# Time-step columns of an input projection: from FP32 products to three products of halves, with the low half made earlier

## The chip, the cores and the metric

The kernel runs on one core of one Trainium2 chip. The metric is the device time of one execution, in microseconds; three executions were timed, and their median is the number that counts. A measurement of this kernel can tell a change of about 0.2% from none.

## The reference, cut to what matters

The program is one layer of a language model on 16 sequences of 256 tokens, width 256: an attention with the softmax over the queries, then a state-space mixer, then a mixture of eight experts of which each token takes two. The change lies in the mixer's input projection:

```python
h = (x - mu) / jnp.sqrt(var + 1e-05) * ln_w + ln_b
zxbcdt = h @ in_proj_w.T                      # 256 -> 1288
z = zxbcdt[..., :D_INNER]                     # 512 columns
xBC = zxbcdt[..., D_INNER:D_INNER + CONV_CH]  # 768 columns
dt = jax.nn.softplus(zxbcdt[..., -NHEADS:] + dt_bias)   # 8 columns, the time steps
...
Y = _ssd(xs * dt[..., None], dt * A, Bm, Cm)
```

## The kernel before, in words

**Halves.** The 4096 tokens are 16 batches of 256. Each batch goes through a front (attention, norm, input projection, convolution), a back (the mixer's state space and output projection) and a routing, and these three overlap: one "half" of the program works on the front of batch n, the back of batch n-1 and the routing of batch n-2, each engine in an order written out by hand (`half` in every engine's block; `p` is the parity of the front's batch, `q` that of the back's). There are sixteen halves with a front, of which the first has no back and the second no routing, then two that drain. After them come eight experts, which take the rest of the time.

**Precision by halves.** A float32 tile is split into a high part rounded to the type fp32r (`hT_hi`, `w_in_hi`) and the remainder (`hT_lo`, `w_in_lo`), and a product is made of three fp32r products, hi by hi, hi by lo and lo by hi: `project` (L1720 to L1729). The columns z and xBC are made so. The eight time-step columns are not: `project_dt` (L1731) multiplies the full `hT` by a copy `w_dt` of the weights' last columns, in FP32. Each of its products has 128 rows of `hT` as the operand that is loaded into TensorE (the stationary one), and 8 columns of weights that pass through; there are two chunks of 128 tokens and two halves of the width, so four products a half. In the trace an FP32 product shows as two weight loads and two matmuls, an fp32r product as one of each.

**Around the change, engine by engine.**

- ScalarE writes `hT_hi` and then the full `hT` (`mixer_input`, L815), and signals `hT_ready`.
- VectorE's order here is `first_y` (a sum and a gating product for the first chunk of y; signals TensorE's transposes), `carried_y` (L1290, the part of y that the carried state gives), `split_hT` (L1174, makes `hT_lo`; signals `hT_split`), `second_y` (three steps, the first on the result of `carried_y`), `dt_in` (adds the bias to the time steps), then the routing's slots, `embedded`, the convolutions with the softplus woven in (`conv`), the second norm (`residual`), and in the next half `query_max`, `mask_scores`, `scale_v`.
- TensorE's order here is `own_chunk`, `choices_before`, `to_yT` of the first chunk (transposes, L1656), `project_dt` (L1736), `project_channels` 0 (L1727, twelve products; waits for `hT_split`), `to_xT` (transposes for the next batch), `project_channels` 1, `to_yT` of the second chunk, `project_channels` 2, `project_out` (L1870). The next half begins with `query_side` (L1686), `project_z` twice (L1727), `scores` (L1702), `state_inputs`, `x_to_rows`, `values` (L1693), two `segment_sums` (L1796; the second waits for `mask_scores`), `attend` (L1711; waits for `scale_v`) and so on to `route` (L1891).
- GpSimd makes the weights' halves in the first half: two casts (L564), the copy `w_dt` (L565), one low half, and the other low half after the first norm's roots.

In `half` of VectorE, ahead of the change:

```python
if b:
    first_y(b, q)
    carried_y(b, q, bank[q][2])
if f:
    split_hT(f, p)
if b:
    second_y(b, q)
if f:
    dt_in(f, p)
```

Of the kernel before, what the change touches and what calls it, by code (L numbers as in the profile page):

```python
# [13 lines left out]
P = 128  # L14
# [101 lines left out]
def lm_block(nc, tokens, emb, w_qT, w_kT, w_v, pos_encT, ln_w, ln_b, in_wT, conv_w, conv_b, dt_bias, A_log,  # L116
# [4 lines left out]
    KD = DM // P  # L121
# [3 lines left out]
    DI = out_wT.shape[0]  # L125
    NH = dt_bias.shape[1]
# [3 lines left out]
    CC = DI + 2 * NS  # L130
# [16 lines left out]
    with ExitStack() as ctx:  # L147
        def sb(name, shape, dt=F32, c=ctx):
            return c.enter_context(nc.sbuf_tensor(name, shape, dt))
# [24 lines left out]
        w_in = staged[:, 0:W_IN].rearrange("p (k n) -> p k n", k=KD)  # L174
# [3 lines left out]
        fb = lambda name, shape, dt=F32: sb(name, shape, dt, first)  # L178
# [10 lines left out]
        wv = fb("wv", [P, KD, DM])  # L189
        w_in_hi = fb("w_in_hi", [P, KD, in_wT.shape[1]], F32R)  # L190
        w_in_lo = fb("w_in_lo", [P, KD, in_wT.shape[1]], F32R)
        w_dt = fb("w_dt", [P, KD, NH])
        posT = fb("posT", [P, KD, L])
        hn = pair("hn", [P, KD, DM])
        hT = [t[:, :, :] for t in hn]
# [31 lines left out]
        def shared(later, *sooner):  # L227

            with ExitStack() as own:
# [74 lines left out]
        bank = [[ctx.enter_context(nc.psum_tensor(f"bank{p}{i}", [P, 512], F32)) for i in range(4)]  # L304
                for p in range(2)]
# [95 lines left out]
        def bc(ap, shape):  # L401
            return ap.to_broadcast(shape)
# [111 lines left out]
        def _(pool):  # L514
            g = nc.gpsimd
# [46 lines left out]
            for k in range(KD):  # L562
                pool.wait_ge(s_win[k], 16)
                g.tensor_copy(w_in_hi[:, k, :], w_in[:, k, :]).then_inc(w_in_split, 1)  # L564
            g.tensor_copy(w_dt[:, :, :], w_in[:, :, DI + CC:])  # L565

            def low_half(k):

# [493 lines left out]
        def _(dve):  # L1062
# [5 lines left out]
            def heads(t):  # L1068
                return t.rearrange("p (h d) -> p h d", h=NH)
# [66 lines left out]
            def half(p, f, b, t, nf, final=False):  # L1136
# [37 lines left out]
                def split_hT(r, p):  # L1174
                    dve.wait_ge(hT_ready[p], hT_ready.now(r, p))
                    vc.tensor_tensor(hT_lo[p][:, :, :], hT[p][:, :, :], hT_hi[p][:, :, :].bitcast(F32), ALU.subtract)\
                        .then_inc(hT_split[p], 1)
# [99 lines left out]
                def gated(r, p, c, last):  # L1277

                    dve.wait_ge(sz_ready[p], sz_ready.now(r, p, c + 1))
                    back.wait(last)  # L1280
                    vc.tensor_tensor(y[p][:, c, :], y[p][:, c, :], sz[p][:, c, :], ALU.mult).then_inc(y_ready[p], 1)

                def first_y(r, p):

                    dve.wait_ge(yd_psum[p], yd_psum.now(r, p, 1))
                    dve.wait_ge(skip_ready[p], skip_ready.now(r, p, 1))
                    own = back.mark(vc.tensor_tensor(y[p][:, 0, :], bank[p][YD_BANK[0]][:, :], xs[p][:, 0, :], ALU.add))
                    gated(r, p, 0, own)

                def carried_y(r, p, src):  # L1290

                    dve.wait_ge(yo_psum[p], yo_psum.now(r, p))
                    carried_y.last = back.mark(vc.tensor_tensor(heads(y[p][:, 1, :]), heads(src[:, :]),
                                                                bc(ea[p][:, :].unsqueeze(2), [P, NH, HD]), ALU.mult))

                def second_y(r, p):

                    back.wait(carried_y.last)
                    dve.wait_ge(skip_ready[p], skip_ready.now(r, p, 2))
                    back.mark(vc.tensor_tensor(y[p][:, 1, :], y[p][:, 1, :], xs[p][:, 1, :], ALU.add))  # L1300
                    back.wait()
                    dve.wait_ge(yd_psum[p], yd_psum.now(r, p))
                    own = back.mark(vc.tensor_tensor(y[p][:, 1, :], bank[p][YD_BANK[1]][:, :], y[p][:, 1, :], ALU.add))
                    gated(r, p, 1, own)
# [138 lines left out]
                q = 1 - p  # L1443
                if b and not f:
# [17 lines left out]
                    for k in range(KD):  # L1462
                        dve.wait_ge(first_high, k + 1)
                        ins = vc.tensor_tensor(xe_lo[0][:, k, :], x_bank[k][:, :], xe_hi[0][:, k, :].bitcast(F32),
                                               ALU.subtract)
# [46 lines left out]
                    router_top(t, p)  # L1512
                if b:
                    first_y(b, q)
                    carried_y(b, q, bank[q][2])
                if f:
                    split_hT(f, p)
                if b:
                    second_y(b, q)
                if f:  # L1520
                    dt_in(f, p)
# [26 lines left out]
                if t:  # L1548
                    routing.close()

            run_batches(vc.Fori, half, PAIRS)

            def low_weights(n, q, w, done):
# [83 lines left out]
        def _(pe):  # L1637
            te = nc.tensor
# [9 lines left out]
            for m in range(KD):  # L1648
                for k in range(KD):
                    ins = te.matmul(bank[0][0][:, m * DM:(m + 1) * DM], wqk_in[:, 0, k, m * P:(m + 1) * P],  # L1650
                                    wqk_in[:, 1, k, :], start=(k == 0), stop=(k == KD - 1))
            ins.then_inc(s_wqk, 1)

            def transposes(p, b, srcs):
                for n, src in enumerate(srcs):
                    ins = te.transpose(bank[p][b][:, n * P:(n + 1) * P], src, ident[:, :])  # L1656
                return ins
# [22 lines left out]
            def half(p, f, b, t, nf, final=False):  # L1680
# [39 lines left out]
                def project(p, dst, transposed, k, tokens_, columns, first_, last_):  # L1720


                    h_hi_, h_lo_ = (t[:, k, tokens_] for t in (hT_hi[p], hT_lo[p]))
                    w_hi_, w_lo_ = (t[:, k, columns] for t in (w_in_hi, w_in_lo))
                    pairs_ = ((h_hi_, w_hi_), (h_hi_, w_lo_), (h_lo_, w_hi_))
                    for n, (h_, w_) in enumerate(pairs_):
                        ins = te.matmul(dst, *((w_, h_) if transposed else (h_, w_)), start=first_ and n == 0,  # L1727
                                        stop=last_ and n == 2)
                    return ins  # L1729

                def project_dt(r, p):  # L1731
                    pe.wait_ge(w_in_split, 2 * KD)
                    pe.wait_ge(hT_ready[p], hT_ready.now(r, p))
                    for c in range(KD):
                        for k in range(KD):
                            ins = te.matmul(bank[p][1][:, c * NH:(c + 1) * NH], hT[p][:, k, c * P:(c + 1) * P],  # L1736
                                            w_dt[:, k, :], start=(k == 0), stop=(k == KD - 1))
                    ins.then_inc(dt_psum[p], 1)

                def project_channels(r, p, i):  # L1740

                    if i == 0:
                        pe.wait_ge(hT_split[p], hT_split.now(r, p))
                    if i == 0 and t:
                        pe.wait_ge(v2T_ready[p], v2T_ready.now(t, p))
                    if i == 1:
                        pe.wait_ge(hu_ready[p], hu_ready.now(r, p))
                    if i == 2 and t:
                        pe.wait_ge(pos_taken[p], pos_taken.now(t, p))
                    for h in range(2):  # L1750
                        m = 2 * GROUPS[i] + h
                        for k in range(KD):
                            ins = project(p, bank[p][XBC_BANK[i]][:, h * L:(h + 1) * L], True, k, slice(0, L),
                                          slice(DI + m * P, DI + (m + 1) * P), k == 0, k == KD - 1)
                    ins.then_inc(xbc_psum[p], 1)
# [169 lines left out]
                q = 1 - p  # L1925
                if b and not f:
# [18 lines left out]
                    for k in range(KD):  # L1945
                        ins = transposes(1, k, [xe[0][:, j, k * P:(k + 1) * P] for j in range(4)])
# [75 lines left out]
                if f:  # L2022
                    project_dt(f, p)
                    project_channels(f, p, 0)
# [4 lines left out]
                if f:  # L2029
                    project_channels(f, p, 1)  # L2030
                if b:
                    to_yT(b, q, 1)
                if f:
                    project_channels(f, p, 2)
# [104 lines left out]
```

## Time and profile before

| | |
|---|---|
| Median of three runs | 905.13 us (904.98 to 906.41) |
| Profiled execution, its own time | 905.44 us |
| Its span, first to last instruction | 903.7 us |
| Mean granted TensorE clock | 1.00 of full speed |
| TensorE matmul, busy | 886.7 us |
| VectorE, busy | 631.9 us |
| ScalarE, busy | 530.4 us |
| GpSimd, busy | 507.2 us |

The span is what the rows of the trace cover; the execution's time is 1.74 us more. All times in rows are microseconds from the first instruction. "PE" is TensorE's matmul, "PEld" its weight load, "DVE" VectorE, "ACT" ScalarE, "POOL" GpSimd. The chain of waits follows the work that ended last back from the end: each of its pieces begins where the one before released it. In the timeline an instruction's start and length are its own, and on VectorE an independent successor may start before its predecessor's recorded end. A bracket at the end of a timeline row is idle time of the engine before it and what ended that.

### The profile page before, as it was taken

The page shows a single profiled execution, that of the slowest core. Times are in us where ns is not written, and L with a number is a line of the kernel's source. Part 1 is how long each engine was busy: PE and PEld are TensorE (multiplying, and loading weights), DVE is VectorE, ACT ScalarE, POOL GpSimd, SP SyncE. Part 2 cuts the span into 40 slices and gives each one's busy share as a digit, 9 for nine tenths or more (in the row PEclk, how much of TensorE's full clock was granted, in tenths as well). Part 3 has the DMA queues.
Part 4 walks back from the last instruction along what each step waited for, and adds up shares of the span by engine and source line. Part 5 has one row for each costly group of instructions (what it writes and reads, how often), then busy time and mean ns, then how long its engine had stood idle before and what let it go on. Part 6 is the DMA issues. An engine that isn't in the chain of part 4 may idle for free.

```text
span 903.7 us, 17534 instructions
## 1 busy us (share of the span) xinstructions
PE 886.7 (98%) x5705; PEld 785.4 (87%) x5705; DVE 631.9 (70%) x1708; ACT 530.4 (59%) x1106; POOL 507.2 (56%) x491
## 2 busy tenths in 40 slices
PE   8999999999999999999999998999999999999998
PEld 7888898888888888888888887899999999999997
DVE  2587889889888988898898864636464646464633
ACT  1677777677777777777777755344444444444433
POOL 5657877877888788778766352232233232323343
PEclk9999999999999999999999999999999999999999
DMA  7940111010001000000000116434343434332221
GB/s 214 325 163 13 36 48 32 20 42 23 24 12 26 13 23 13 26 14 20 17 4 13 48 31 215 118 72 117 71 113 74 110 75 103 79 85 53 24 59 47
DMA packets 49381, 59.11 MB, mean 65 GB/s; under 512 B 6288, under 2 KB 44667, under 8 KB 49344
## 3 DMA queue, kind: packets, MB, share of 16 engines
q1 hardware_dynamic: 35904, 42.14, 14.4%
q0 software_dynamic: 13440, 16.50, 10.7%
q8 instruction: 20, 0.33, 0.1%
q14 instruction: 17, 0.14, 0.0%
HBM read 33.62 MB, written 30.67 MB: 71 GB/s over the span
## 4 chain that ended last, share of the span: by engine, by line
PE 82%; DVE 4%; DMA 4%; SPq 3%; issue 3%; ACT 2%; POOL 1%; another core or an unknown queue 0%; DVEq 0%; POOLq 0%; ACTq 0%
PE bank L1666 12%; PE bank L1665 12%; PE bank L1667 12%; PE bank L1727 10%; PE bank L1870 5%; PE bank L1656 5%; PE bank L1838 4%; PE bank L1796 3%; PE bank L1711 3%; SPq L448 3%; DMA w_raw<-w 3%; PE bank L1693 2%; PE bank L1702 2%; PE bank L1686 2%; PE bank L2055 1%
## 5 line engine op out<-in xcount | busy, mean ns | idle before, releaser
L726 POOL DMA_INDIRECT out<-ye,tok_slot x56 | 95.7, 1710 | 229.8 <-DMA out<-ye,tok_slot 125.8
L920 ACT ACTIVATE hf<-bank 128x512 f32<-128x512 f32 x128 | 79.4, 620 | 184.0 <-PE bank L1667 181.4
L1114 DVE TENSOR_TENSOR h_lo<-hf,h_hi 128x512 fp32r<-128x512 f32 x128 | 88.6, 693 | 100.9 <-ACT h_hi L921 98.5
L1232 DVE SCALAR_TENSOR_TENSOR xc<-bank,cw,xc 128x253 f32<-128x253 f32 (+2 forms) x288 | 128.3, 470 | 1.7 <-ACT xc L836 0.2
L1665 PE MATMUL bank<-xe_hi,w_hi 128*128 128x512 f32 x256 | 101.0, 394 | 1.5 <-ACT h_hi L921 1.2
L1666 PE MATMUL bank<-xe_lo,w_hi 128*128 128x512 f32 x256 | 100.5, 393 | 0.0
L1667 PE MATMUL bank<-xe_hi,w_lo 128*128 128x512 f32 x256 | 100.4, 392 | 0.0
L663 POOL DMA_INDIRECT slots_dram<-rows,slot x64 | 64.6, 1010 | 52.6 <-DVE slot L1393 26.3
L921 ACT ACTIVATE h_hi<-bank 128x512 fp32r<-128x512 f32 x128 | 79.6, 622 | 0.0
L1665 PE MATMUL bank<-first_w_hi,h_hi 128*128 128x256 f32 x256 | 72.8, 284 | 2.5 <-DVE h_lo L1114 2.5
L1665 PE MATMUL bank<-w_hi,h_hi 128*128 128x256 f32 x256 | 73.0, 285 | 0.0
L1666 PE MATMUL bank<-w_lo,h_hi 128*128 128x256 f32 x256 | 72.4, 283 | 0.0
L1667 PE MATMUL bank<-w_hi,h_lo 128*128 128x256 f32 x256 | 72.4, 283 | 0.0
L1666 PE MATMUL bank<-first_w_lo,h_hi 128*128 128x256 f32 x256 | 71.4, 279 | 0.0
L1667 PE MATMUL bank<-first_w_hi,h_lo 128*128 128x256 f32 x256 | 71.4, 279 | 0.0
L1838 PEld LDWEIGHTS bank<-xdt,seg 128*128 128x128 f32 x480 | 57.1, 192 | 15.8 <-issue 15.8
L1606 DVE TENSOR_SCALAR ye<-bank,w_slot 128x256 f32<-128x256 f32 x58 | 28.0, 483 | 57.6 <-PE bank L1667 56.7
L605 POOL TENSOR_TENSOR seg_hi<-tri,a_hi 128x1024 fp32r<-128x1024 f32 x31 | 58.7, 1893 | 5.5 <-DVE a_lo L1217 5.5
L1665 PEld LDWEIGHTS bank<-xe_hi,w_hi 128*128 128x128 f32 x256 | 48.1, 188 | 12.8 <-ACT h_hi L921 2.2
L605 POOL TENSOR_TENSOR seg_lo<-tri,a_lo 128x1024 fp32r<-128x1024 f32 x31 | 58.6, 1889 | 0.0
L1727 PE MATMUL bank<-hT_hi,w_in_hi 128*128 128x256 f32 x192 | 58.2, 303 | 0.1
L1870 PE MATMUL bank<-w_out,yT 128*128 128x256 f32 x256 | 58.2, 379 | 0.0
(266 smaller groups left out, 2624.1 us busy)
## 6 DMA issues: line engine op xcount, KB each, us to landing
w_raw<-w SPq DMA_DIRECT2D x16, 1024.0 KB
slots_dram<-zero_row SPq DMA_DIRECT2D x1, 8320.0 KB, 29.7
xe<-slots_dram SPq DMA_DIRECT2D x16, 520.0 KB, 4.6
out<-hb SPq DMA_DIRECT2D x16, 256.0 KB, 2.1
w_raw<-in_wT SPq DMA_DIRECT2D x2, 644.0 KB, 5.9
out<-zero_row SPq DMA_DIRECT2D x1, 1024.0 KB, 32.0
slots_dram<-rows,slot POOLq DMA_INDIRECT x64
out<-ye,tok_slot POOLq DMA_INDIRECT x64
```

Of the source, the lines that this page charges most:

```text
L605: ins = g.tensor_tensor(part[p][:, c, :, :], bc(tri[:, :].unsqueeze(1), [P, NH, P]), bc(a_part[p][:, c, :].unsqueeze(2).bitcast(F32), [P, ...
L726: g.indirect_dma_start(out, bass.IndirectOffsetOnAxis(ap=tok_slot[q][:, j:j + 1], axis=0), ye[q][:, j, :], None, compute_op=ALU.add).then_ ...
L920: sc.activation(hf[m % 2][:, :], h_bank[i % H_BANKS][:, :], ACT.Gelu_apprx_tanh).then_inc(hf_ready, 1)
L921: sc.activation(h_hi[:, m, :], h_bank[i % H_BANKS][:, :], ACT.Gelu_apprx_tanh).then_inc(hhi_ready, 1)
L1114: vc.tensor_tensor(h_lo[:, m, :], hf[m % 2][:, :], h_hi[:, m, :].bitcast(F32), ALU.subtract)\
L1232: ins = vc.scalar_tensor_tensor(out=xc[p][:, m, back:], in0=bank[p][XBC_BANK[i]][:, h * L:(h + 1) * L - back], scalar=cw[:, m, TAPS - 1 - ...
L1665: te.matmul(out_, hi, rhi, start=first_, stop=False)
L1666: te.matmul(out_, hi, rlo, start=False, stop=False)
L1667: return te.matmul(out_, lo, rhi, start=False, stop=last_)
L1727: ins = te.matmul(dst, *((w_, h_) if transposed else (h_, w_)), start=first_ and n == 0, stop=last_ and n == 2)
L1838: ins = te.matmul(bank[p][YD_BANK[c]][:, h * HD:(h + 1) * HD], seg[p][:, c, h, :], xdt[p][:, c, h * HD:(h + 1) * HD], start=True, stop=True)
L1870: ins = te.matmul(bank[where][0][:, c * DM:(c + 1) * DM], yT[p][:, c, k, :], w_out[:, k, :], start=(k == 0), stop=(k == KI - 1))
```

## The change

The copy `w_dt` goes, and `project_dt` takes its columns from `w_in_hi` and `w_in_lo` through `project`: twelve fp32r products in place of four FP32 ones, and it waits for `hT_split` where it waited for `hT_ready`. `project_channels` loses its own wait for `hT_split`. On VectorE `split_hT` is put ahead of `carried_y`.

```diff
-        w_dt = fb("w_dt", [P, KD, NH])
...
             for k in range(KD):
                 pool.wait_ge(s_win[k], 16)
                 g.tensor_copy(w_in_hi[:, k, :], w_in[:, k, :]).then_inc(w_in_split, 1)
-            g.tensor_copy(w_dt[:, :, :], w_in[:, :, DI + CC:])
...
                 if b:
                     first_y(b, q)
+                if f:
+                    split_hT(f, p)
+                if b:
                     carried_y(b, q, bank[q][2])
-                if f:
-                    split_hT(f, p)
-                if b:
                     second_y(b, q)
...
                 def project_dt(r, p):
                     pe.wait_ge(w_in_split, 2 * KD)
-                    pe.wait_ge(hT_ready[p], hT_ready.now(r, p))
+                    pe.wait_ge(hT_split[p], hT_split.now(r, p))
                     for c in range(KD):
                         for k in range(KD):
-                            ins = te.matmul(bank[p][1][:, c * NH:(c + 1) * NH], hT[p][:, k, c * P:(c + 1) * P],
-                                            w_dt[:, k, :], start=(k == 0), stop=(k == KD - 1))
+                            ins = project(p, bank[p][1][:, c * NH:(c + 1) * NH], False, k, slice(c * P, (c + 1) * P),
+                                          slice(DI + CC, DI + CC + NH), k == 0, k == KD - 1)
                     ins.then_inc(dt_psum[p], 1)
...
                 def project_channels(r, p, i):
-                    if i == 0:
-                        pe.wait_ge(hT_split[p], hT_split.now(r, p))
```

## Rows read from the trace of the kernel before

**Rows 1.** The page's first part: busy time, share of the span, instructions

```profile
PE 886.7 (98%) x5705; PEld 785.4 (87%) x5705; DVE 631.9 (70%) x1708; ACT 530.4 (59%) x1106; POOL 507.2 (56%) x491
```

**Rows 2.** Chain of waits, a half in the middle: start, length, what

```profile
270.79 0.03 PE bank L1904
...
271.43 0.79 PE bank L1736 x8
...
274.19 1.43 PE bank L1727 x12
...
277.49 3.46 PE bank L1870 x16
...
290.07 0.46 PE bank L1796 x2
...
291.34 1.99 PE bank L1711 x8
```

**Rows 3.** VectorE's timeline around the moved step and up to the next scale_v

```profile
270.03 0.69 DVE L1281 TENSOR_TENSOR y<-y,sz 128x512 f32<-128x512 f32 x1
270.63 0.68 DVE L1293 TENSOR_TENSOR y<-bank,ea 128x512 f32<-128x512 f32 x1
271.24 0.68 DVE L1176 TENSOR_TENSOR hT_lo<-hn,hT_hi 128x512 fp32r<-128x512 f32 x1
271.83 0.68 DVE L1300 TENSOR_TENSOR y<-y,xs 128x512 f32<-128x512 f32 x1
272.55 0.69 DVE L1303 TENSOR_TENSOR y<-bank,y 128x512 f32<-128x512 f32 x1
...
273.99 0.16 DVE L1181 TENSOR_TENSOR dty<-bank,dtb 128x16 f32<-128x16 f32 x1
...
275.65 0.47 DVE L1232 SCALAR_TENSOR_TENSOR xc<-bank,cw,xc 128x255 f32<-128x255 f32 x1
...
290.59 0.69 DVE L1161 TENSOR_TENSOR v<-bank,rinv 128x512 f32<-128x512 f32 x1
```

**Rows 4.** TensorE's weight loads in that half, timeline

```profile
271.16 0.97 PEld L1736 LDWEIGHTS bank<-w_dt,hn 128*128 128x128 f32 x8
...
290.60 0.19 PEld L1796 LDWEIGHTS bank<-seg_hi,below_r 128*128 128x128 f32 x1 [0.51 <-issue]
290.71 0.19 PEld L1796 LDWEIGHTS bank<-seg_lo,below_r 128*128 128x128 f32 x1
```

**Rows 5.** Weight-load groups by line: busy, mean ns, idle before and its releaser

```profile
L1727 PEld LDWEIGHTS bank<-hT_hi,w_in_hi 128*128 128x128 f32 x192 | 36.3, 189 | 0.4 <-ACT hu L811 0.4
```

**Rows 6.** ScalarE's timeline in the same half

```profile
269.15 1.02 ACT L820 ACTIVATE hn<-bank,lnb,lnw 128x256 f32<-128x256 f32 x2
...
273.79 1.02 ACT L836 ACTIVATE xc<-bank,cb,cw 128x256 f32<-128x256 f32 x2 [0.81 <-PE bank L1727]
```

**Rows 7.** Chain of waits in the third and the fourth half

```profile
74.47 0.93 PE bank L1796 x4
75.41 1.92 PE bank L1711 x8
...
104.95 1.12 PE bank L1796 x4
...
106.08 1.99 PE bank L1711 x8
```

**Rows 8.** Chain of waits in the sixteenth half

```profile
476.13 0.93 PE bank L1796 x4
```

**Rows 9.** VectorE's timeline in the first half

```profile
27.55 0.69 DVE L1176 TENSOR_TENSOR hT_lo<-hn,hT_hi 128x512 fp32r<-128x512 f32 x1 [5.28 <-ACT hn L820]
```

**Rows 10.** The sixteenth half, timelines of ScalarE, VectorE and GpSimd

```profile
490.37 1.02 ACT L836 ACTIVATE xc<-bank,cb,cw 128x256 f32<-128x256 f32 x2 [0.81 <-PE bank L1727]
...
491.61 0.48 DVE L1232 SCALAR_TENSOR_TENSOR xc<-bank,cw,xc 128x255 f32<-128x255 f32 x1
...
498.14 0.73 POOL L632 TENSOR_TENSOR rms<-msq,neg_half 128x2 f32<-128x2 f32 x1 [0.60 <-issue]
```

More of the change, by code:

```diff
@@ L1514, in half @@
                     first_y(b, q)
-                    carried_y(b, q, bank[q][2])
                 if f:
@@ L1518, in half @@
                 if b:
+                    carried_y(b, q, bank[q][2])
                     second_y(b, q)
```

## The prediction

> **What bounds the kernel now.** I read the page's busy times first: TensorE is busy for 98% of the span, VectorE for 70% [rows 1]. That says where to look, not whether TensorE ever waits. The chain of waits through a half in the middle answers that: it runs on TensorE almost without a break, and the step of the change is one piece of it, 0.79 us [rows 2]. So whatever TensorE does longer there is on the path, unless it waits later in the half for someone who is not later himself. It does. Between the end of `values` (290.07) and the end of `attend` (291.34 + 1.99 = 293.33) lie 3.26 us [rows 2]. In the third half, which TensorE enters late because it had waited for the first weights, the same stretch takes 75.41 + 1.92 - 74.47 = 2.86 us [rows 7]. The 0.40 us between them are TensorE waiting for VectorE's masked scores and scaled values. VectorE's timeline says why: `scale_v` starts at 290.59 and ends at 291.28, `attend` follows at 291.34, so a semaphore takes some 0.05; and TensorE could have released `scale_v` at 290.07 + 0.05, 0.47 before it started [rows 2, 3]. In the steady halves two engines thus set the pace almost together, and a small delay of TensorE is swallowed. That cover is what the forecast turns on.
>
> **The products.** Removed: four FP32 products, which the trace shows as eight loads and eight matmuls. Added: twelve fp32r products with twelve loads. Only 8 columns pass through, so the load sets the rate: the eight loads cover 0.97 us, of which the last takes 0.19, so they come (0.97 - 0.19) / 7 = 0.11 apart [rows 4]. Does an fp32r load cost as much? No fp32r product with few columns is in the trace. Two fp32r loads that follow one another after a wait, with nothing in their way, come 290.71 - 290.60 = 0.11 apart [rows 4], and an fp32r load lasts 189 ns, as the FP32 one does with 0.19 us [rows 4, 5]. The nearest rows so give 0.11, and 4 x 0.11 = 0.44 us more per half. The bounds: fp32r products of 256 columns take 1.43 / 12 = 0.12, so at most 1.43 - 0.79 = 0.64 more; the bf16 products of 8 columns just before take 0.03 each [rows 2], so at best 12 x 0.03 - 0.79 = -0.43. The upper row has the load's type and the lower one hasn't, hence 0.11.
>
> Here the numbers of products mislead. With 256 columns an FP32 product takes 3.46 / 8 = 0.43 us and an fp32r one 0.12 [rows 2], so three for one would save time. By the Trainium skill (FP8 and Floating Point Precision, TensorE Precision Notes) true FP32 takes four passes through the array; the wide rows agree. By that rule alone the step would fall to 3/4 of 0.79, 0.59 us. With 8 columns the passes are not what takes the time, so I hold to the loads.
>
> **The new wait.** TensorE now needs `hT_lo` before the time steps. VectorE's gating product of the first chunk starts at 270.03, the next instruction at 270.63; in the new order that one is `split_hT`, done after 0.68 at 271.31, and TensorE can load at 271.36. Before, its first load started at 271.16 [rows 3, 4]. That is 0.20 us of waiting; with the 0.44, TensorE is 0.64 later. `split_hT` itself doesn't wait: ScalarE has finished `hT` at 269.15 + 1.02 = 270.17 [rows 6]. Behind the waiting instruction on TensorE are queued the time steps, the first channels, the next batch's transposes and all else of the half. Of those who wait for them, `dt_in` starts at 273.99, and the products would be done at 271.43 + 0.79 + 0.64 = 272.86 [rows 2, 3]: covered. The first convolution is nearer: ScalarE has its input ready at 273.79 + 1.02 = 274.81 and VectorE comes at 275.65 [rows 3, 6], so 0.84 against 0.64, still covered. `scale_v` is next, with 0.47: it moves by 0.64 - 0.47 = 0.17. TensorE's own path allows 0.40, so by it 0.24. I take 0.2 per half.
>
> **The new order on VectorE.** `carried_y` now stands directly before the step that needs its result. Independent neighbours start 271.24 - 270.63 = 0.61 apart, a dependent pair 272.55 - 271.83 = 0.72 [rows 3]: 0.12 more on VectorE per half. While TensorE is late by more, that hides under `scale_v`'s new wait (0.12 against 0.17); without that delay it would cost 0.12 per half by itself. The removed GpSimd copy saves nothing: the low half behind it waits for the norm's roots in between.
>
> **The sum, by halves.** There are sixteen of these steps.
> - First and second: in the first, TensorE must wait until `split_hT` ends, where before it waited for the same thing as that step, which VectorE stood idle for [rows 9]: 0.69 + 0.05, and with the 0.44 some 1.2 late. The second half adds 0.44 and swallows 0.4 in its wait for `hu` [rows 5]. The bounds are 1.3, if nothing else of these halves gives way, and 0, if the transfer of the first expert's weights, which the chain of waits follows through these halves, hides it all; neither end is nearer by a row, so I take the middle, 0.7.
> - Third and fourth: the cover is only 1.12 + 1.99 - 2.86 = 0.25 [rows 7], so 0.4 each: 0.8.
> - Fifth to fourteenth: 10 x 0.2 = 2.0.
> - Fifteenth: the sixteenth half's segment sums take 0.93 without a wait [rows 8], so nothing covers it: 0.6.
> - Sixteenth: the first convolution starts at 491.61, its input is ready at 490.37 + 1.02 = 491.39 [rows 10]; with 0.64 more it starts at 492.08 (0.05 for the semaphore), 0.45 late. Behind it on VectorE stands the mean square that GpSimd's root waits for at 498.14 [rows 10], and behind that root the segment products for which TensorE is idle. So 0.45.
>
> Together 4.55 us, nearly all in the first 520 us; the experts follow unchanged. The profiled execution took 905.44, which is 0.31 over the median, so about 909.9 for it and 905.13 + 4.5 = 909.6 as the median.
>
> **Rivals.**
> 1. *The products get cheaper.* The step falls to 0.59 or below, its own saving pays for the new wait, and TensorE is not late. Then VectorE's 0.12 in ten halves and in the last is what remains: 1.3 us, 906.4, no change that can be told. For it speaks the passes' count on wide products; against it the 0.11 between fp32r loads. By the Trainium skill (TensorE: Matmul & The Clock Gate, Weight-path perf modes) the fast weight load is on when the type is not FP32, which would let fp32r loads in as quickly as bf16 ones; the trace shows 189 ns for an fp32r load, the length of an FP32 one [rows 4, 5], so it does not look so here. It is not slower from the point where twelve products take no more than 0.59, 0.05 each.
> 2. *No cover.* What releases VectorE's scores and values depends on TensorE's delayed work after all (through ScalarE's queue, say), so that 0.64 is paid in all fourteen halves after the second: 9.0 + 0.7 + 0.45, 915.3 us. Against it: `scale_v`'s 0.47 and the convolution's 0.84 are measured.
> 3. *Faster.* Loads as quick as bf16 ones and no dependent gap on VectorE: TensorE gains up to 0.43 - 0.20 = 0.23 in the few halves where nothing else sets the pace, three or so: 904.4. I see nothing in the rows for the gap not to come.
>
> Within the forecast's own case the loads may take 0.12 each: 0.84 late per half, 0.7 + 1.2 + 4.0 + 0.8 + 0.65 = 7.4, 912.5. With 0.10 it is 4.0, 909.1.
>
> **How the numbers follow.** Forecast's case 0.74, of which 0.04 ends below 906.9 (more cover than I count); rival 1 0.16; rival 2 0.07; rival 3 0.03. A measurement of this kernel tells 0.2%, 1.8 us, from no change. Slower by more: 0.70 + 0.07 = 0.77; within: 0.04 + 0.16 = 0.20; faster: 0.03. The range for 8 in 10 leaves out rivals 2 and 3 and takes in most of rival 1: 906.3 to 912.6.
>
> **What would show it.** In the changed kernel's chain the time-step piece should be about 1.2 us with 12 records, its loads 0.11 apart, with a gap of 0.2 before it that VectorE's `hT_lo` ends; the stretch from `values` to the end of `attend` should shrink from 3.26 towards 2.9, `scale_v` should be seen waiting for `values`, and `carried_y` should be followed after 0.72. Wrong would be: loads closer than 0.06 (rival 1), or the stretch unshrunk and each half 0.6 longer (rival 2).

## The result and the profile after

The changed kernel takes 917.55 us (median of four runs, 917.32 to 917.78) against 905.06 (904.46 to 906.41) for the kernel before: a ratio of 1.0137, with a 95% interval of 1.0125 to 1.0149. That is 12.5 us slower. The forecast was 909.6 and its range ended at 912.6.

The page's first part, which answers to [rows 1], hides it, because TensorE is as busy as it was:

```profile
PE 899.0 (98%) x5769; PEld 799.5 (87%) x5769; DVE 632.9 (69%) x1708; ACT 530.8 (58%) x1106; POOL 496.0 (54%) x490
```

64 more matmuls (4 in each of sixteen halves), 12.3 us more busy time and the same 98%. At 0.11 apart the 64 come to 7.0 us, so other products have become longer too. The list of cores gives the hint; before, the mean clock was 1.00:

```profile
core 0: 915.6 us, clock 0.992
```

The page's strip of the granted clock (40 slices of 23 us) shows a 9 everywhere, so I cut the span finer. These are windows of the changed kernel; columns: stretch, length, busy time of PE, PEld, DVE, ACT, POOL with the number of instructions, granted clock, DMA share, GB/s:

```profile
28.60:29.80 1.20, 1.13 (x11) 1.16 (x11) 0.00 (x0) 0.04 (x1) 0.90 (x2) 0.99 1.08 335
29.80:33.10 3.30, 3.30 (x17) 3.30 (x17) 0.17 (x1) 0.00 (x0) 2.83 (x2) 0.50 1.09 336
...
183.40:186.80 3.40, 3.40 (x18) 3.40 (x18) 2.05 (x9) 0.93 (x3) 0.70 (x5) 0.50 0.27 54
308.40:309.70 1.30, 1.30 (x13) 1.30 (x13) 1.23 (x3) 1.23 (x3) 1.05 (x2) 0.99 0.28 60
309.70:313.10 3.40, 3.40 (x18) 3.40 (x18) 2.06 (x10) 0.89 (x2) 0.71 (x5) 0.50 0.21 54
313.10:316.00 2.90, 2.90 (x27) 2.90 (x27) 2.90 (x11) 1.45 (x6) 2.29 (x3) 1.00 0.03 5
...
436.00:439.40 3.40, 3.40 (x18) 3.40 (x17) 2.09 (x10) 0.98 (x4) 0.71 (x5) 0.50 0.28 52
```

Four times, for some 3.4 us each, TensorE is granted 0.50, that is 1.2 GHz in place of 2.4. Each stretch begins within 0.4 us of the start of the last of the twelve new 8-column products (the first stretch a little ahead of it, the others behind it), and in each TensorE is busy for the whole time, as the profile counts it; the ends of matmuls are modelled there. It was so ahead of the last three too (1.30 of 1.30 us ahead of 309.7). Ahead of the first, where it waits for `hT` with filler products, it was busy for 1.75 of the 2.80 us up to 28.60.

The chain of waits shows what a fall does to one half. First a half at full clock, then the next one, which is not:

```profile
277.03 2.90 PE bank L1725 x24
279.93 0.44 PE bank L1654 x4
280.36 1.42 PE bank L1725 x12
...
308.12 4.05 PE bank L1725 x24
312.18 0.85 PE bank L1654 x4
313.03 1.50 PE bank L1725 x12
```

The first row of each holds the twelve time-step products and the first twelve channel products (all on L1725 now). It takes 4.05 in place of 2.90, and the transposes behind it 0.85 in place of 0.44. The starts of `attend` (L1709) give the lengths of the halves:

```profile
171.03 1.93 PE bank L1709 x8
203.78 1.99 PE bank L1709 x8
235.07 1.93 PE bank L1709 x8
...
265.19 0.92 PE bank L1792 x4
266.11 1.94 PE bank L1709 x8
297.15 1.94 PE bank L1709 x8
330.16 1.99 PE bank L1709 x8
```

They are 32.75, 31.29, 31.04, 31.04 and 33.01 us apart; before, 30.88 (from 106.08 to 291.34 in six halves [rows 2, 7]). So a half costs 0.16 more by itself, and a half in which the clock falls some 1.7 to 2.0 more than that, with 0.25 left over for the next.

What the forecast said of an ordinary half is there. The loads and VectorE's order, in timelines that answer to [rows 4] and [rows 3]:

```profile
276.37 0.42 PEld L1654 LDWEIGHTS bank<-ident,y 128*128 128x128 f32 x4
...
276.90 0.19 PEld L1725 LDWEIGHTS bank<-w_in_hi,hT_hi 128*128 128x128 f32 x1
277.01 0.19 PEld L1725 LDWEIGHTS bank<-w_in_lo,hT_hi 128*128 128x128 f32 x1
277.12 0.19 PEld L1725 LDWEIGHTS bank<-w_in_hi,hT_lo 128*128 128x128 f32 x1
...
278.12 0.19 PEld L1725 LDWEIGHTS bank<-w_in_hi,hT_lo 128*128 128x128 f32 x1
278.24 0.19 PEld L1725 LDWEIGHTS bank<-hT_hi,w_in_hi 128*128 128x128 f32 x1
```

```profile
265.31 0.69 DVE L1159 TENSOR_TENSOR v<-bank,rinv 128x512 f32<-128x512 f32 x1 [0.19 <-PE bank L1691]
...
276.10 0.68 DVE L1174 TENSOR_TENSOR hT_lo<-hn,hT_hi 128x512 fp32r<-128x512 f32 x1
276.70 0.68 DVE L1291 TENSOR_TENSOR y<-bank,ea 128x512 f32<-128x512 f32 x1
277.42 0.76 DVE L1298 TENSOR_TENSOR y<-y,xs 128x512 f32<-128x512 f32 x1
```

Twelve loads, 0.11 apart, in 1.34 us; `scale_v` now waits for `values` (L1691), 0.19 us in this half; `carried_y` is followed after 0.72. The first row is the loads of the transposes ahead of the time steps; how much of the 0.53 us from there to the first new load is the new wait is told below, with e10.

### The profile page after: what moved, and what is told of

Read it like the earlier page. It is cut to its first block, busy times and chain, and to the rows that moved or that the text cites. A ratio compares the mean times of both kernels' runs of the same rounds, so it can differ in the third digit from the quotient of the medians.

```text
span 915.6 us, 17647 instructions
## 1 busy us (share of the span) xinstructions
PE 899.0 (98%) x5769; PEld 799.5 (87%) x5769; DVE 632.9 (69%) x1708; ACT 530.8 (58%) x1106; POOL 496.0 (54%) x490
## 3 DMA queue, kind: packets, MB, share of 16 engines
HBM read 33.62 MB, written 30.67 MB: 70 GB/s over the span
## 4 chain that ended last, share of the span: by engine, by line
PE 85%; DVE 5%; ACT 3%; issue 2%; POOL 2%; DMA 1%; another core or an unknown queue 0%; SPq 0%; POOLq 0%; DVEq 0%; ACTq 0%
PE bank L1725 13%; PE bank L1663 12%; PE bank L1664 12%; PE bank L1665 12%; PE bank L1866 5%; PE bank L1654 5%; PE bank L1834 5%; PE bank L1709 3%; PE bank L1792 3%; PE bank L1700 3%; PE bank L1684 3%; PE bank L1691 2%; PE bank L1825 1%; PE bank L2051 1%; DMA w_raw<-w 1%
## 5 line engine op out<-in xcount | busy, mean ns | idle before, releaser
L834 ACT ACTIVATE xc<-bank,cb,cw 128x256 f32<-128x256 f32 x96 | 48.5, 561 | 36.2 <-PE bank L1725 29.7
L1725 PE MATMUL bank<-hT_hi,w_in_hi 128*128 128x256 f32 x192 | 60.2, 314 | 0.0
```

## The experiments

Two theories stood at the start. By the **clock theory** some 8 of the 12.5 us come from the four stretches at half clock, which the run of 8-column products brings about, and the rest is the forecast's own sum. By the **loads theory** the twelve loads and the wait cost 0.64 in nearly every half, as in the forecast's second rival, and the clock only goes along. A third, the **order theory**, put it down to VectorE's order. All differences below are against runs of the kernel before on the same chip (904.8 to 905.0).

**The new order alone (e1_order).** The kernel before with:

```diff
                     first_y(b, q)
-                    carried_y(b, q, bank[q][2])
                 if f:
                     split_hT(f, p)
                 if b:
+                    carried_y(b, q, bank[q][2])
                     second_y(b, q)
```

> The kernel before with VectorE's new order alone (the low half ahead of the carried part of y), products in FP32 as before. Clock theory (most of the 12.4 us comes from four stretches in which TensorE is granted half its clock behind the twelve 8-column products, some 1.9 us each, and the rest from the loads and the wait): no such stretch, mean clock 1.00, and 0 to 1.5 us over the kernel before, 905 to 906.6. Order theory (VectorE's dependent pair delays every half): over 908, with the clock at 1.00. Loads theory (the twelve loads and the wait cost 0.64 in nearly every half, and the clock only goes along): as the clock theory here.

907.38 us, ratio 1.0025 (1.0015 to 1.0036), clock 1.00: 2.5 us, more than the clock theory's 0 to 1.5 and not the order theory's over 908. Its chain has `attend` at

```profile
107.02 1.99 PE bank L1711 x8
...
293.13 1.99 PE bank L1711 x8
```

so (293.13 - 107.02) / 6 = 31.02 a half, 0.14 over before. Here TensorE is not late at all, `scale_v` waits for VectorE's own step before it (0.03 to 0.04 us, as before), and VectorE's dependent pair costs its full 0.12 and a little more.

**Order and wait (e2_order_wait).** The same, and `project_dt` waits for `hT_split` in place of `hT_ready`; four FP32 products still.

> The new order and the new wait (the time steps wait for the low half), but four FP32 products of 8 columns, so eight loads. Clock theory: mean clock 1.00 and 906 to 908, the 0.20 of waiting being covered in most halves. Order theory: over 912. Loads theory: 0.2 of the 0.64 per half, some 908 to 909.

907.63 us, ratio 1.0029 (1.0019 to 1.0040), clock 1.00. The wait is there in the timeline of the loads,

```profile
273.19 0.97 PEld L1736 LDWEIGHTS bank<-w_dt,hn 128*128 128x128 f32 x8 [0.25 <-issue]
```

0.25 us of it, and the half is 31.04 long: 0.02 more than without. So the wait is covered, as forecast, and the order theory and the wait together leave 9.7 of 12.5 us unexplained.

**The products moved or spread (e3_dt_behind, e4_interleaved).** The changed kernel with

```diff
-                    project_dt(f, p)
                     project_channels(f, p, 0)
+                    project_dt(f, p)
```

> The changed kernel with the twelve 8-column products moved behind the first twelve channel products of 256 columns, all the rest as in the changed kernel (the wait for the low half then stands ahead of the channels). Clock theory: the 8-column products no longer follow the other products of few columns at once, so fewer than four stretches at half clock; with none 908 to 911, and some 1.9 us more for each that remains. Loads theory: as many loads, so as the changed kernel, 916 to 918, whatever the clock.

and with each time-step product behind one channel product (`w_` and `h_` are the parts of `project`; the diff is cut):

```diff
+                            for n, (lo_h, hi_w) in enumerate(parts):
...
+                                ins = te.matmul(bank[p][XBC_BANK[0]][:, h * L:(h + 1) * L],
+                                                w_[:, k, DI + m * P:DI + (m + 1) * P], h_[:, k, :],
...
+                                dt_ins = te.matmul(bank[p][1][:, c * NH:(c + 1) * NH],
+                                                   h_[:, kd, c * P:(c + 1) * P], w_[:, kd, DI + CC:DI + CC + NH],
```

> The changed kernel with each of the twelve 8-column products behind one of the first twelve channel products of 256 columns, so that no two of them follow one another; same products, same loads, same wait. Clock theory: no stretch at half clock, mean clock 1.00, 907 to 911. Loads theory: if the loads hide behind the wide products 908 to 910, if they don't 916 to 918; the 24 products would take 2.3 in the first case and 2.9 us in the second.

910.86 us (ratio 1.0066, 1.0049 to 1.0083) and 911.63 us (1.0072, 1.0056 to 1.0089). No stretch at half clock is left in either before the program's last microseconds; the list of cores has 0.999 for the first and, for the second,

```profile
core 0: 910.3 us, clock 1.000
```

Same products, same loads, same wait, and 6 to 7 us less than the changed kernel: against the loads theory. The second is above the 907 to 911 that the clock theory gave for it. Interleaving hides no load: a wide product with its narrow one takes 0.23 in the chain, so the 24 take some 2.8, nearly as one after the other. Both pay 31.24 to 31.26 a half, 0.2 more than the changed kernel at full clock. In both, `scale_v` again waits for VectorE's own step (0.03 to 0.04 us in the fourth to fifteenth halves), so VectorE sets the pace there. That the time steps, or the channels, come too late for it is likely, but I did not test it.

**The products broken up (e7_broken_up).** To keep the timing as it was: six time-step products, three channel products, the other six, then the other nine channel products.

```diff
+                    steps(0)
+                    channels(0, 3)
+                    steps(1).then_inc(dt_psum[p], 1)
+                    channels(3, 12).then_inc(xbc_psum[p], 1)
```

> The changed kernel with three of the first channel products (256 columns) between the first six and the last six of the 8-column products; same products, loads and wait, and the channels end no later than in the changed kernel. Clock theory: no stretch at half clock, and with the halves of 31.05 us that the changed kernel has where its clock is full, 908.5 to 910.5. Loads theory: 916 to 918.

910.35 us (1.0056, 1.0039 to 1.0073), with one stretch at half clock, in the first half (31.1 to 34.5), and none after it; halves of 31.07. That is at the upper end of what the clock theory gave, with one stretch more; the mean clocks of its four executions are 0.998 to 0.999, those of the changed kernel's four 0.990 to 0.992.

**Count or type (e5_eight, e6_six_fp32).** Eight fp32r products, without the term of the high half by the weights' low half; and six FP32 products, twelve loads, with two more into columns that nobody reads:

```diff
+                            for n, h_ in enumerate((hT_hi[p], hT_lo[p])):
+                                ins = te.matmul(bank[p][1][:, c * NH:(c + 1) * NH], h_[:, k, c * P:(c + 1) * P],
+                                                w_in_hi[:, k, DI + CC:DI + CC + NH], start=(k == 0 and n == 0),
+                                                stop=(k == KD - 1 and n == 1))
```

```diff
+                    for k in range(KD):
+                        ins = te.matmul(bank[p][1][:, KD * NH:(KD + 1) * NH], hT[p][:, k, 0:P],
+                                        w_dt[:, k, :], start=(k == 0), stop=(k == KD - 1))
```

> The changed kernel without the product of high half by low weights: eight fp32r products of 8 columns in place of twelve (the time steps then lack that term), so as many loads as FP32 has, in the new order and with the new wait. If an fp32r load costs what an FP32 load costs (0.11), and the clock goes by how long the run of few-column products is: as FP32 products with order and wait, 907.6 within 0.7, mean clock 1.00. If the type sets the clock (an fp32r product of 8 columns counts for less work than an FP32 one, which goes through twice): stretches at half clock, 1.9 us each, 909 to 916. If the loads theory were right and the clock cost nothing: 907 to 909 with stretches or without.

> New order, new wait and FP32 products, six in place of four (two more into columns that nobody reads), so twelve loads of FP32. If the clock goes by the length of the run of few-column products: stretches at half clock as in the changed kernel, 914 to 918. If it goes by the type: mean clock 1.00, and 907.6 plus what 0.44 us a half is worth after the cover, 909 to 911, which is then the price of the twelve loads without the clock.

The eight: 909.55 us (1.0043, 1.0029 to 1.0057) with two stretches (from 30.6 and 180.8); four FP32 products, which have as many loads, with the same order and wait had none in e2's profile and took 907.63. The six FP32 products: 914.92 us (1.0106, 1.0089 to 1.0123) with three stretches, of which the chain and the windows show one:

```profile
307.11 0.93 PE bank L1736 x8
308.04 0.45 PE bank L1739 x4
308.49 2.60 PE bank L1727 x12
```

```profile
309.00:311.00 2.00, 2.00 (x11) 2.00 (x11) 1.63 (x8) 0.00 (x0) 0.10 (x1) 0.50 0.34 78
```

The twelve channel products take 2.60 in place of 1.52 at full clock. So the fall is not a matter of fp32r: a longer run of FP32 products brings it about too. But at eight loads the type made a difference, or the place in time did; neither of my two simple versions holds alone. That difference is not firm either: two of e2's eight executions have a mean clock of 0.997, which is about one stretch more than its profile shows, at no visible cost in time (907.12 and 907.60).

**The products alone (e8b_low_last).** VectorE in the order of before; the eight products with `hT_hi` come first and wait for `hT_ready` only, then the four with `hT_lo` behind the wait for `hT_split`:

```diff
+                    pe.wait_ge(hT_ready[p], hT_ready.now(r, p))
...
+                            for n, w_ in enumerate((w_in_hi, w_in_lo)):
+                                te.matmul(bank[p][1][:, c * NH:(c + 1) * NH], hT_hi[p][:, k, c * P:(c + 1) * P],
+                                          w_[:, k, at], start=(c == 0 and k == 0 and n == 0), stop=False)
                     pe.wait_ge(hT_split[p], hT_split.now(r, p))
...
+                            ins = te.matmul(bank[p][1][:, c * NH:(c + 1) * NH], hT_lo[p][:, k, c * P:(c + 1) * P],
+                                            w_in_hi[:, k, at], start=False, stop=(c == KD - 1 and k == KD - 1))
```

> The products alone: VectorE in the order of the kernel before, the eight products with the high half first and the four with the low half last, and the wait for the low half between them, so that it is over when they get there; twelve loads. Clock theory: the run of few-column products is as long, so some stretches at half clock, 1.9 us each, over 905.5 to 908 without them (the 0.44 of the loads against a cover of 0.40): 909 to 916 with two to four. Loads theory: 0.44 in fourteen halves, 911 to 912, whatever the clock. If neither the clock falls nor the loads show: 905 to 907, and this order of the products is the better form of the change.

909.78 us (1.0050, 1.0033 to 1.0067), with two stretches at half clock (from 88.2 and 337.3). In its other steady halves the starts of `attend` are 30.89 to 30.96 apart, on average 30.91 against 30.88 before. That could not be if the loads cost 0.44 in every half, and it put the question plainly: what would the twelve loads cost if the clock stayed?

**More columns, same loads (e9_wide64, e9_wide128, e10_low_last_wide64).** Each product lets the last 64 (or 128) columns of the weights pass instead of the last 8, and `dt_in` reads the last 8 of the result:

```diff
-                            ins = project(p, bank[p][1][:, c * NH:(c + 1) * NH], False, k, slice(c * P, (c + 1) * P),
-                                          slice(DI + CC, DI + CC + NH), k == 0, k == KD - 1)
+                            ins = project(p, bank[p][1][:, c * 64:(c + 1) * 64], False, k, slice(c * P, (c + 1) * P),
+                                          slice(DI + CC + NH - 64, DI + CC + NH), k == 0, k == KD - 1)
```

e10 is the same edit on e8b.

> The changed kernel in which each of the twelve products lets 64 columns of the weights pass, the last 64, of which the time steps are the last 8; same number of products and loads, same order and wait, and no longer if the load sets the rate. Clock theory, in the form that few columns passing for long is what the granted clock answers to: fewer stretches at half clock than the changed kernel's four, none if 64 columns are enough, then 909 to 910.5. Loads theory, or a clock that goes by the number of instructions or loads: four stretches and 916 to 918.

> The same with 128 columns passing in each product. Clock theory: no stretch at half clock, 909 to 910.5, whatever 64 columns did. Loads theory or a clock by instructions: 916 to 918.

> The products alone as before (VectorE in the order of the kernel before, high halves first, low half last), with 64 columns passing in each. Its halves at full clock took 30.90 us with 8 columns, those of the kernel before 30.89. Clock theory: no stretch at half clock or fewer than the two there, and with none 905 to 907, so the twelve loads by themselves cost next to nothing. Loads theory: 908 to 911, as with 8 columns.

This decides between the two theories. With 64 columns the changed kernel takes 909.11 us (1.0047, 1.0031 to 1.0062), with 128 columns 909.38 (1.0051, 1.0035 to 1.0066), and neither has a stretch at half clock before the program's end. The instructions and loads are as many, in the same order, behind the same wait; the loads come 0.11 apart as before, and the piece of 24 products takes 2.92 against 2.90:

```profile
273.50 0.19 PEld L1725 LDWEIGHTS bank<-w_in_hi,hT_hi 128*128 128x128 f32 x1
273.61 0.19 PEld L1725 LDWEIGHTS bank<-w_in_lo,hT_hi 128*128 128x128 f32 x1
```

```profile
273.62 2.92 PE bank L1725 x24
```

Only the columns differ (and where `dt_in` reads), eight times as much streaming for nothing, and of the 12.5 us over the kernel before 4.3 are left. The other executions agree with the profiled ones: the mean clocks are 0.990 to 0.992 in all four of the changed kernel and 0.998 to 1.000 in the eight of these two. One gap is left: the changed kernel was not timed again on the chip of e9 and e10, and the versions with stretches in their steady halves (e5, e6, e8b) ran on another. But e7 ran on the same chip as these three and points the same way: its twelve products, broken up, kept the clock in every half but the first, where e6 fell three times and e8b twice.

Windows of e9_wide64 over the products and what follows them:

```profile
273.00:275.00 2.00, 2.00 (x23) 1.87 (x20) 1.93 (x4) 1.35 (x3) 1.70 (x2) 1.00 0.20 37
275.00:277.00 2.00, 2.00 (x19) 2.00 (x19) 1.81 (x7) 0.58 (x2) 0.61 (x5) 1.00 0.35 88
```

e10, the products alone with 64 columns, takes 905.80 us, ratio 1.0010 (1.0001 to 1.0019): 1.0 us over the kernel before, as the clock theory said. Its chain has

```profile
107.16 1.94 PE bank L1709 x8
...
272.60 0.81 PE bank L1736 x8
273.42 0.45 PE bank L1741 x4
...
292.59 1.93 PE bank L1709 x8
```

(292.59 - 107.16) / 6 = 30.91 a half, against 30.88, with 1.26 us of time-step products where before had 0.79. From the transposes ahead of them to the end of the first channels that makes TensorE some 0.4 later, and it is covered but for 0.03. e10 doesn't wait for `hT_lo` ahead of its first load, so it also shows the size of that wait:

```profile
271.94 0.42 PEld L1654 LDWEIGHTS bank<-ident,y 128*128 128x128 f32 x4
272.33 0.19 PEld L1736 LDWEIGHTS bank<-w_in_hi,hT_hi 128*128 128x128 f32 x1
```

From the transposes' first load to the first new one it takes 272.33 - 271.94 = 0.39; in the changed kernel 276.90 - 276.37 = 0.53. The new wait is 0.14 us there.

Its profile has one stretch at half clock, from 546.6, in another place: at the start of the experts, where TensorE had been idle for 2.24 us, waiting for a transfer.

```profile
546.02 1.42 PE L2058 MATMUL bank<-ident,xe 128*128 128x128 f32 x8 [2.24 <-DMA xe<-slots_dram]
```

## Why the prediction was wrong

Taken apart by the runs, the 12.5 us are:

| part | by which runs | us | forecast |
|---|---|---|---|
| VectorE's order | order alone, less before | 2.5 | 1.3 by itself (in eleven halves), hidden under TensorE's delay |
| the wait | order and wait, less order alone | 0.25 | covered: 0.64 with the loads, 0.2 left in a steady half |
| twelve loads for eight, on top of these | 64 columns, less order and wait | 1.55 | (with the wait) |
| these three | 64 columns, less before | 4.3 | 4.5 |
| half clock | 12.5 less 4.3 | 8.2 | none |

The first three rows are what each part adds to those above it. They overlap: the twelve loads alone, without order and wait, cost 1.0 (e10).

- **The loads were right in size.** Twelve, 0.11 apart, as forecast. By the passes' count the step would have been 0.59; from the first load to the one behind the last it is 1.34. An 8-column product costs its load.
- **The wait was about right.** 0.20 forecast; 0.25 in e2, some 0.14 in an ordinary half of the changed kernel.
- **The sum without the clock was right in its mechanism.** The first two halves were to cost 0.7: in e9_wide64 the third half's `attend` starts at 76.07 against 75.41, 0.66. The next two were to cost 0.4 each: 31.06 and 31.14 against 30.67 and 30.78. A steady half was to cost 0.2: 0.16. The parts fit too. VectorE's order alone was to cost 0.12 a half and costs 0.14 (e1); the loads alone were to pass the cover by 0.44 - 0.40 = 0.04 and cost 0.03 (e10). With both, `scale_v` waits for TensorE's `values` in every half of e9_wide64 from the fourth to the fifteenth (0.17 to 0.35 us), so VectorE's pair hides beneath TensorE's delay, as forecast.
- **One term was mis-sized.** The fifteenth half was to cost 0.6; in e9_wide64 the sixteenth's `attend` comes 31.28 after the fifteenth's, before 31.23. Up to there e9_wide64 is 3.3 us later, where the forecast had 4.1, so that its 4.3 in all comes so near to 4.55 is in part luck. Three slips of arithmetic change nothing: 0.72 - 0.61 is 0.11 and not 0.12, 492.08 comes 0.47 and not 0.45 after 491.61, and rival 2 counts the sixteenth half twice.
- **The step that failed** is the sum: "Together 4.55 us, nearly all in the first 520 us". It adds what each part costs at the granted clock of before, 1.00, and has no term for the clock. In "The products" I bounded the twelve products from above by 256-column products, 0.64 more per half, and took that for the worst that could happen. It bounds the products' own time only. What they did was to make the 3.4 us behind them run at 1.2 GHz, four times in sixteen, and that is 8.2 of the 12.5 us. I had the mean clock in front of me and never asked what could change it, since TensorE would not be idle for longer.
- By the Trainium skill (TensorE: Matmul & The Clock Gate, HAM oscillation — how this bites in real kernels) the clock falls where TensorE stands idle, in waits for a transfer. The stretch of e10 at 546.6 agrees. Those of the changed kernel don't: TensorE is busy for 1.30 of 1.30 us ahead of 309.7, and the pause ahead of the first stretch stands in e9_wide64 as well (1.81 of 2.90 us busy), without a fall behind it. Here the measurement decides: being busy in the profile was not enough.
- **The rivals.** "No cover" (915.3) comes nearest in time, but its mechanism did not occur: the stretch from the segment sums to the end of `attend` shrank to 0.92 + 1.94 = 2.86, as forecast for a covered delay. "The products get cheaper" and "faster" fell with the loads.

What one stretch costs: 8.2 / 4 = 2.0 us. In 3.4 us at half speed 1.7 us of work is done, so the rest comes 1.7 late; a delay of that size uses up the cover, and the next half still shows 0.25. Nearly the same price comes out of e8b against e10, each less its own kernel before: (4.75 - 0.99) / 2 = 1.9.

**Open** is why the clock fell in just these four halves of sixteen, since the same products run in all, and why eight fp32r products brought it down twice where four FP32 ones with as many loads did not in e2's profile. In the changed kernel three of the stretches stand 126.3 us apart (183.4, 309.7, 436.0) and in e6 too, at 182.2, 308.5 and 434.8, which suggests that the place in time has a part in it. I have not tried to shift the steps in time, and nothing else, to see whether the stretches move to other halves. Nor is it shown that twelve such products in a row are enough by themselves: in every version five bf16 products of 8 columns and four transposes stand close ahead of the time steps, and in e3, where twelve wide products stand between, the same twelve in a row brought no fall.

No version beat the kernel before. The best form of the change, e10, is level with it within 0.2%.

## What to carry to other kernels

When a change replaces products by more and narrower ones on a TensorE that is always busy, look at the granted clock in fine windows behind them, not only at the busy share: the cost may lie in the work that follows. If narrow products in a row cannot be avoided, let more columns pass under the same load, or break the run up with wide ones. Here 64 columns cost 0.02 us a half and left no fall ahead of the experts; broken up, the products cost about as little (halves of 31.07 against 31.04) and one fall was left. And where two engines set the pace together, time the delay of each alone: TensorE's 0.4 was swallowed here but for 0.03, VectorE's 0.14 showed in full.

## What the runs showed of the hardware that was not expected

- TensorE's clock went from 2.4 to 1.2 GHz for 3.4 us while the engine was fully busy in the profile, behind twelve products of 8 columns. With 64 columns under the same loads it stayed at 1.00 in all sixteen halves, and the piece took 2.92 against 2.90 us.
- An fp32r product of 64 columns cost no more than one of 8: the loads came 0.11 us apart in both.
- Wide and narrow products taken in turn hide no loads in each other: 0.23 us a pair, what the two cost one after the other.
